# Small attentions: first half of the output projection moved beside the last turning, and the units after it taken by halves of the rows

### Which function is being tuned?

```python
def _mha(xq, xkv, Win, bi, Wout, bout, nh):
    q = (xq @ Win[:, :h] + bi[:h]).reshape(b, sq, nh, hd).transpose(0, 2, 1, 3)
    ...
    probs = jax.nn.softmax(scores, axis=-1)
    ctx = jnp.einsum('bhqk,bhkd->bhqd', probs, v)
    return ctx.transpose(0, 2, 1, 3).reshape(b, sq, h) @ Wout + bout
...
causal_ctx = _mha(hidden_states, hidden_states, ca_Win, ca_bin, ca_Wout, ca_bout, CAUSAL_HEADS)
ctx = ctx * (1.0 - CAUSAL_W) + causal_ctx * CAUSAL_W
meta_ctx = _mha(ctx, ctx, mc_Win, mc_bin, mc_Wout, mc_bout, META_HEADS)
ctx = ctx * (1.0 - META_W) + meta_ctx * META_W
return ctx @ Wo + bo
```

### What does the change do?

`wide_attention` gets `next_weight`. With it, the output of group 0 is moved by ScalarE behind the exps of group 1 (before: by VectorE behind the softmax of group 1). The filler ahead of the last turning has 14 products for 21. Behind the first head's turning TensorE does the k = 0 products of units 0 and 1 of the output projection, behind the second head's those of units 2 and 3. `feature_projection` does only the k = 1 products, without filler before and behind, in the order of row halves (n, m) for (m, n), in banks 2, 3, 0, 1. `mc` starts its first unit when two of four units are mixed, and `out_projection` its first two tiles, in banks 2 and 3.

```diff
-def out_projection(c, use, out_use, feat, chunks, weight, weights, feat_ready, bias, early=()):
+def out_projection(c, use, out_use, feat, chunks, weight, weights, feat_ready, bias, early=(), feat_first=None):
...
-    ring = 4
+
+    ring, first_bank = 4, 2 if feat_first else 0
...
-        for sem, value in feat_ready:
-            pe.wait_ge(sem, value)
         for t in range(TT):
+            for sem, value in {0: feat_first or feat_ready, 2: feat_ready}.get(t, ()):
+                pe.wait_ge(sem, value)
...
+        def beside_turning(pe, h):
+
+            if next_weight is None:
+                return
+            if h == 0:
+                pe.wait_ge(o_moved, 2 * (g0 + 1))
+                early_features(c, pe, next_weight, out, (0, 1))
+            else:
+                pe.wait_ge(shifted, heads * (g0 + 2))
+                early_features(c, pe, next_weight, out, (2, 3))
...
-                        keep_busy(c, pe, UNIT_BANK, 21)
-                    turn(g)
+                        keep_busy(c, pe, UNIT_BANK, 14)
+                    turn(g, beside_turning)
...
+                if more and next_weight is not None:
+                    move_o(g, slot)
...
-                if late_output and last:
-                    outputs = [] if slot == 0 else [(g - 1, 0), (g, 1)]
-                else:
-                    outputs = [(g, slot)]
-                for o in outputs:
-                    move_o(*o)
+                if next_weight is None or g:
+                    move_o(g, slot)
...
+def feature_bank(u):
+
+    return (2, 3, 0, 1)[u]
+
+
+def early_features(c, pe, weight, xin, units):
+
+    for u in units:
+        n, m = divmod(u, DC)
+        pe.matmul(c.psum[:, feature_bank(u), :], weight[:, 0, m * P:(m + 1) * P], xin[:, 0, n * BANK:(n + 1) * BANK],
+                  start=True, stop=False)
...
-        keep_busy(c, pe, 3, 7)
         for sem, value in ready:
             pe.wait_ge(sem, value)
         for u in range(DC * NH):
-            m, n = divmod(u, NH)
-            for k in range(DC):
-                ins = pe.matmul(c.psum[:, u, :], weight[:, k, m * P:(m + 1) * P],
-                                xin[:, k, n * BANK:(n + 1) * BANK], start=(k == 0), stop=(k == DC - 1))
-            ins.then_inc(done, 1)
-        keep_busy(c, pe, 7, 7)
+            n, m = divmod(u, DC)
+            pe.matmul(c.psum[:, feature_bank(u), :], weight[:, 1, m * P:(m + 1) * P], xin[:, 1, n * BANK:(n + 1) * BANK],
+                      start=False, stop=True).then_inc(done, 1)
...
-        None, [(mixed_done, 4)], (10, 8), wide_tiles["mc"])
+        None, [(mixed_done, 4)], (10, 8), wide_tiles["mc"], xin_ready_first=[(mixed_done, DC)],
+        next_weight=w["mc_Wout"])
...
-    stages.append(out_projection(c, norm_use, out_use, k_all, DC, w["Wo"], weights, [(final_done, 4)], bo))
+    stages.append(out_projection(c, norm_use, out_use, k_all, DC, w["Wo"], weights, [(final_done, 4)], bo,
+                                 feat_first=[(final_done, DC)]))
```

More of the change, by code:

```diff
@@ L351, in tensor @@
             for k in range(chunks - 1 if t in early else 0, chunks):
-                ins = pe.matmul(c.psum[:, t % ring, 0:D], feat[:, k, t * P:(t + 1) * P],
+                ins = pe.matmul(c.psum[:, (first_bank + t) % ring, 0:D], feat[:, k, t * P:(t + 1) * P],
                                 weight[:, k, :], start=(k == 0), stop=(k == chunks - 1))
@@ L359, in vector @@
             dve.wait_ge(out_done, TT * out_use + t + 1)
-            dve.tensor_tensor(c.x_tok[:, t, :], c.psum[:, t % ring, 0:D], c.x_tok[:, t, :],
+            dve.tensor_tensor(c.x_tok[:, t, :], c.psum[:, (first_bank + t) % ring, 0:D], c.x_tok[:, t, :],
                               ALU.add).then_inc(x_ready, 1)
@@ L1061, in wide_attention @@
                    scratch_free, first_units, w_tile=None, xin_ready_first=None, banks_free=(), middle=None,
-                   before_last_turn=None, w_pos=None, split=None):
+                   before_last_turn=None, w_pos=None, split=None, next_weight=None):
     s = Stage()
@@ L1084, in wide_attention @@
     unit_dve = 4 if positions else 0
-    late_output = not positions
     v_bias = [c.sb(f"{name}_vb{i}", [P, 1], F32, scope) for i in range(2)]
@@ L1270, in scores, with turn @@
                         ins.then_inc(scores_done, 1)
-        def turn(g):
+        def turn(g, beside=None):
             for h in range(heads):
@@ L1280, in turn @@
                 ins.then_inc(turned, 1)
+                if beside:
+                    beside(pe, h)
         def turned_moved(g):
@@ L1331, in tensor, with output @@
         body(groups // 2 - 1, last=True)
+    def output(g, e):
+        return (out[:, g, :].rearrange("p (q e n) -> p e q n", e=2, n=P)[:, e],
+                c.psum[:, O_BANK + e, :].rearrange("p (q n) -> p q n", n=P))
     def scalar(act, first):
@@ L1358, in move_turned, with move_o @@
                 act.activation(probs_t[h][:], c.psum[:, TURN_BANK + h, :], ACT.Copy).then_inc(pt_moved[h], 1)
+        def move_o(g, slot):
+            act.wait_ge(v_bias_copied, g0 + g + 1)
+            for e in range(2):
+                act.wait_ge(pv_done, 2 * (g0 + g) + e + 1)
+                dst, src = output(g, e)
+                act.activation(dst, src, ACT.Identity, bias=v_bias[slot][:]).then_inc(o_moved, 1)
         def body(pair, last=False):
@@ L1418, in move_o @@
                 dve.wait_ge(pv_done, 2 * (g0 + g) + e + 1)
-                dst = out[:, g, :].rearrange("p (q e n) -> p e q n", e=2, n=P)[:, e]
-                src = c.psum[:, O_BANK + e, :].rearrange("p (q n) -> p q n", n=P)
+                dst, src = output(g, e)
                 dve.tensor_scalar(dst, src, 1.0, v_bias[slot][:], ALU.mult, ALU.add).then_inc(o_moved, 1)
@@ L1778, in scalar @@
             act.wait_ge(done, u + 1)
-            move_act(act, u, c.psum[:, u, :])
+            move_act(act, u, c.psum[:, feature_bank(u), :])
     def vector(dve):
@@ L1914, in second_self_attention @@
         None, [(x_ready, TT * norm_use)], (8, 8), wide_tiles["ca"], banks_free=[(p_moved, 3 * units)],
-        middle=core.start)
+        middle=core.start, next_weight=w["ca_Wout"])
     narrow_scope.close()
```

### What does the profiler show before the change?

The page is one execution under the profiler, slowest core; times in us unless marked ns, Lnnn a source line. Parts: engine busy times, 40 slices in busy tenths (PEclk is TensorE's granted clock), DMA queues, the critical chain, the costliest instruction groups (busy, mean ns, idle before and its releaser), DMA issues.

```text
span 822.1 us, 19592 instructions
## 1 busy us (share of the span) xinstructions
PE 748.5 (91%) x7755; PEld 544.7 (66%) x7755; DVE 547.5 (67%) x1242; ACT 381.3 (46%) x993; POOL 268.2 (33%) x318
## 2 busy tenths in 40 slices
PE   6899999799999997999888999979988799998997
PEld 3688888547877776857746777655454464656876
DVE  5578787643565644599856888867669852357677
ACT  1467766223333331075636777751346632422453
POOL 3746675353211500030026555531023203300451
PEclk9999999999999999999999999999999999998899
DMA  5411022021000201013201111700000000000011
GB/s 163 132 51 40 29 63 94 1 63 47 25 24 24 80 2 52 0 40 88 80 14 40 40 41 40 225 4 1 0 1 2 2 2 1 22 1 1 26 32 52
DMA packets 26050, 33.75 MB, mean 41 GB/s; under 512 B 3809, under 2 KB 17265, under 8 KB 25970
## 3 DMA queue, kind: packets, MB, share of 16 engines
q1 hardware_dynamic: 25970, 32.63, 13.0%
HBM read 31.55 MB, written 1.05 MB: 40 GB/s over the span
## 4 chain that ended last, share of the span: by engine, by line
PE 63%; DVE 15%; ACT 14%; issue 4%; DMA 2%; POOL 1%; SPq 0%; DVEq 0%; ACTq 0%; POOLq 0%
ACT L1p L895 7%; PE psum L1232 5%; PE psum L352 5%; PE psum L72 5%; PE psum L73 4%; PE psum L74 4%; PE psum L1203 3%; PE psum L456 3%; PE psum L823 3%; PE psum L80 3%; PE psum L1873 3%; PE psum L813 3%; PE psum L836 2%; PE psum L1258 2%; PE psum L1217 2%
## 5 line engine op out<-in xcount | busy, mean ns | idle before, releaser
L895 ACT ACTIVATE L0p<-psum,L0nm 128x256 f32<-128x256 f32 x128 | 59.0, 473 | 42.2 <-DVE L0nm L929 42.1
L895 ACT ACTIVATE L1p<-psum,L1nm 128x256 f32<-128x256 f32 x128 | 58.9, 472 | 32.3 <-DVE L1nm L929 32.3
L80 PE MATMUL psum<-ones_bf,identity_bf 128*128 128x512 bf16 x207 | 49.2, 391 | 7.8 <-POOL identity_bf L165 7.8
L929 DVE TENSOR_REDUCE L1nm<-psum 128x1 f32<-128x256 f32 (+1 forms) x96 | 42.9, 503 | 6.0 <-PE psum L813 5.9
L1400 DVE TENSOR_REDUCE a_nm<-psum 128x8 f32<-128x512 f32 x16 | 11.0, 686 | 53.3 <-PE psum L1266 53.3
L929 DVE TENSOR_REDUCE L0nm<-psum 128x1 f32<-128x256 f32 (+1 forms) x96 | 42.9, 503 | 1.4 <-PE psum L813 1.4
L80 PEld LDWEIGHTS psum<-ones_bf,identity_bf 128*128 128x128 bf16 x207 | 20.3, 101 | 32.6 <-DMA half_rows<-in_half_rows 7.8
L2454 DVE SCALAR_TENSOR_TENSOR x_tok<-psum,m_prob,x_tok 128x256 f32<-128x256 f32 x64 | 26.9, 474 | 13.2 <-PE psum L74 13.2
L1232 PEld LDWEIGHTS psum<-ahead_ctx,a_xp 128*128 128x128 f32 x256 | 29.2, 192 | 6.3 <-issue 3.2
L823 PE MATMUL psum<-identity,L0p 128*128 128x128 f32 x256 | 33.2, 273 | 0.0
L823 PE MATMUL psum<-identity,L1p 128*128 128x128 f32 x256 | 33.2, 273 | 0.0
(11 more groups left out here) (334 smaller groups left out, 2262.8 us busy)
## 6 DMA issues: line engine op xcount, KB each, us to landing
L0ctx<-in_ctx SPq DMA_DIRECT2D x16, 256.0 KB, 2.7
ahead_ctx<-in_ctx SPq DMA_DIRECT2D x16, 256.0 KB, 2.7
L1ctx<-in_ctx SPq DMA_DIRECT2D x16, 256.0 KB, 2.6
ahead_ctx<-in_L_attn_w SPq DMA_DIRECT2D x8, 385.5 KB, 3.0
f_raw<-in_w_t SPq DMA_DIRECT2D x8, 256.0 KB, 3.4
x_tok<-in_x SPq DMA_DIRECT2D x2, 512.0 KB, 4.9
a_wo<-in_L_attn_out_kernel SPq DMA_DIRECT2D x1, 1024.0 KB, 7.1
m_up_raw<-in_L_ffn_W SPq DMA_DIRECT2D x8, 128.0 KB, 2.3
```

Of the source, the lines that this page charges most:

```text
L80: pe.matmul(c.psum[:, bank, :].rearrange("p (a n) -> p a n", n=P), c.identity_bf[:], bc(c.ones_bf[:], 1, BANK // P), start=True, stop=True)
L895: ins = act.activation(probs[slot][:, i, :], c.psum[:, i, 0:NKV], ACT.Exp, bias=neg_max[:, slot, i:i + 1], accum_out=row_sum[:, slot, i:i ...
L929: dve.tensor_reduce(neg_max[:, n % 2, low:high], c.psum[:, low:high, 0:NKV], AX.X, ALU.max, negate=True).then_inc(max_done, 1)
```

### How fast was the old version?

| | us |
|---|---|
| median of 3 runs (lowest, highest) | 821.13 (820.73, 824.18) |
| the profiled execution, its own time | 823.91 |
| its span in the profile | 822.1 |
| TensorE busy in the span | 748.5 (91%) |
| VectorE busy | 547.5 (67%) |
| ScalarE busy | 381.3 (46%) |
| 674 to 683 us: TensorE / VectorE / ScalarE busy | 8.24 / 7.27 / 2.45 |
| 683 to 690 us: the same | 7.00 / 2.08 / 2.06 |
| 727 to 735 us: the same | 8.00 / 2.51 / 2.40 |

### What did the forecast say?

The prediction took a chain almost wholly through TensorE and short moves, without transfers, as the bound where the change acts. Gains of 3.6 us behind the first attention and the same behind the second sum to 7.2 us: 814.0 us, range 812.0 to 817.5.

### Did it help?

Faster: a run takes 0.92% less time than it did.

The changed kernel takes 813.3 us (median of 17 runs, 810.95 to 819.59), the kernel before 821.13 us (17 runs, 818.59 to 825.2). The ratio is 0.9908, 95% interval 0.9888 to 0.9928: on 821.13 us that is 7.6 us less (5.9 to 9.2). The profiled execution has a span of 813.1 us, before 822.1.

A forecast was written before the change was run, and what follows sets the result against it.

The forecast's parts named there:

- a sum of 7.2 us: Behind both small attentions: the next stage starts 3.6 us sooner at each, at 687.95 instead of 691.55 behind the first.
- The next stage starts on half of the rows: Behind each small attention: two of four mixed units suffice, so the 1.51 us wait for the last unit's move and mixing goes.
- Half of the projection goes ahead of the values: In each small attention: four of eight projection products, 3.54 us, go early; 1.55 us come back as later values.
- The step that failed: Ahead of the early products: ScalarE moves group 0's output in two pieces of some 0.70 us until 677.7, then they start.
- The way to the other side: Before each projection: 1.5 us idle halves the clock, next 14 us could take twice as long, ending near 842 us; held unlikely.
- The smaller loss of 1 to 3 us by late moves: Late moves cost 1 to 3 us; held likelier than the clock's fall; slower by over 0.5% had chance 0.06.

### Why was the prediction right, and what in it was not?

The time was forecast at 814.0 us by a sum of 7.2 us; measured were 813.3 us and a ratio of 0.9908 (7.6 us less). The traces bear out the sum: the stretch from the last scores of the first small attention to the end of the products with Wo fell from 71.6 to 64.4 us, by 7.25.

**The main cause** is that TensorE reached the next stage 3.44 us sooner behind the first small attention and 3.54 us sooner behind the second. Work and waits left a chain that runs mainly through TensorE, and no other path ended late enough to give the time back. Two things left it, each worth about half.

- *The next stage starts on half of the rows.* It no longer waits for the move and mixing of the last of four parts. Forecast: 1.51 us at each attention. With this part alone added to the kernel before the stretch fell by 3.4 us, and with it alone taken out of the changed kernel it grew by 3.4 us. The forecast had 3.0 us for both places; the rest is that the next stage's first products also took 6.98 and 7.04 us in place of 7.13 and 7.16, and that the wait behind the second attention, `mc`, was 1.60 us.
- *Half of the projection goes ahead of the values.* Forecast: 3.54 us leave the projection and 1.55 us come back as later values. Measured: the projection took 3.70 us in place of 7.08, which is 3.4, and the values ended 11.17 us after the start of the last scores in place of 9.60, which is 1.57 later. The wait from there to the projection fell from 1.62 to 1.50 us. That makes 1.9 us at each attention. The changed kernel with its next stages waiting for all four units, which has this part and not the other, has a stretch of 67.8 us, 3.9 less than the kernel before. With the filler behind the last scores at 21 products again, for 14, the changed kernel lost 1.9 us of this gain in the stretch: once TensorE has useful work up to the values, filler ahead of it delays everything behind.

**The step that failed** is what releases the early products. The prediction said that they wait for ScalarE's two moves of group 0's output, 0.70 us each, until 677.7, and it left out the first head's turning altogether. In the trace of the changed kernel the two moves took 1.25 us together and ended at 675.34 + 1.25 = 676.59. The turning of the first head began at 676.39, after TensorE had waited for VectorE's softmax of that head, and the early products began at 676.88, behind its last transpose (a turning takes 0.44 us, as the second one shows). So the softmax and the turning set their start, and ScalarE was done 0.3 us earlier. The last scores of the changed kernel came 0.83 us earlier than before, which lies in the spread of the six traces (670.91 to 672.23); with that added the start is 677.71, the forecast 677.7. That the two agree is luck: the moves were counted too long, and the turning, which was not counted, ends where they had been expected to end. It matters for the next change: by these rows a faster move of group 0's output would bring nothing here. No run tried it.

**The way to the other side** was a granted clock fallen by half through the bare idle time ahead of the projection. It did not come. TensorE idled for 1.57 us there, and the clock was 1.00 in all windows from 640 to 745 us. The smaller loss of 1 to 3 us by late moves did not come either: the remaining products started 1.50 us behind the values, about as forecast. The kernel before without its filler around the projection idled for 1.5 us at two places of each attention, kept 1.00 too, and took 822.8 us against 823.07 (ratio 0.9991, 0.9963 to 1.0018). The same run answers the other easy reading, that the removed filler was itself the gain: it had covered waits for VectorE and ScalarE, and without it those waits show bare, with the stretch at 71.6 us as before. The Trainium skill, page "TensorE: Matmul & The Clock Gate", section "Loop structure matters more than you think", says that copies of a result out of PSUM by VectorE do not cool TensorE. The trace agrees: behind VectorE's moves the granted clock is 1.00.

**What stays open.** How much of the 3.8 us would remain if VectorE still moved group 0's output was not run. Nor was the kernel before with 14 fillers and nothing else. Its softmax of the second head ends late, by this row of the timeline before:

```profile
678.03 0.69 DVE L1411 TENSOR_TENSOR ca_p<-ca_p,ca_rs 128x512 f32<-128x512 f32 x1
```

From 678.72 a turning (0.44), ScalarE's move of it (0.60) and two short gaps (0.04 and 0.11) lead to about 679.9 for the values, which started at 680.18. So by an estimate the shorter filler alone could bring some 0.3 us at each attention, not the 3.8 us. The total time carries the noise of the other stages: at this interval (5.9 to 9.2 us) it cannot tell 7.2 from 7.6.

### What carries over to other kernels?

An instruction on the chain of waits by name need not be worth its time: filler that ended just when a wait would have ended cost nothing when taken out (ratio 0.9991), but seven more of the same products ahead of useful work, at each of two places, cost 1.9 us in all. To take time from a chain through one engine, open the accumulations whose inputs are early in that engine's idle time, and let the next stage start on the part of its input that comes first; the two added up here, 3.8 and 3.4 us. Count each gain as what leaves the chain less what it pushes back on the same engine, and name the releaser of every moved piece, since a right number can come from a wrong releaser.

### What did the runs show of the hardware beyond that?

The stage behind, the expert layer, runs with a granted clock that differs from one execution to the next, though its code is the same. Executions of the changed kernel alone have mean granted clocks over the whole span from 0.987 (span 817.8 us) to 0.999 (809.8 us). Windows of the kernel before, of the changed kernel, and of the changed kernel with the next stages waiting for all four units (busy us of PE, PEld, DVE, ACT and POOL, then the granted clock):

```profile
752.00:760.00 8.00, 7.84 (x41) 6.95 (x42) 4.48 (x8) 4.09 (x7) 0.00 (x0) 0.75 0.01 2
```

```profile
752.00:760.00 8.00, 7.36 (x32) 6.13 (x33) 4.46 (x20) 3.70 (x7) 2.62 (x3) 0.71 0.00 0
```

```profile
752.00:760.00 8.00, 8.00 (x59) 7.46 (x59) 4.57 (x20) 4.92 (x10) 1.60 (x3) 1.00 0.00 0
```

The first product of this layer starts at 752.16, 744.08 and 748.31 us in these three executions, and from there to the end of the span it is 69.9, 69.0 and 65.9 us. The third kept its full clock up to its last products and was 3 to 4 us shorter. That is why its span of 814.2 us is only 1.1 us above the changed kernel's, though its stretch is 3.4 us longer, and why single executions cannot rank such kernels. At half clock a product of the same shape takes nearly twice as long, as two rows of the changed kernel's chain of waits show (start us, us, what), with the windows that they lie in:

```profile
746.87 0.23 PE psum L72
...
753.59 0.43 PE psum L72
```

```profile
745.00:747.00 2.00, 1.81 (x9) 1.14 (x8) 1.97 (x4) 1.44 (x4) 0.00 (x0) 1.00 0.00 0
...
753.00:755.00 2.00, 2.00 (x6) 1.61 (x5) 1.22 (x7) 0.30 (x2) 0.00 (x0) 0.50 0.00 0
```

The first took 0.23 us at a granted clock of 1.00, which is 2.4 GHz, the second 0.43 us at 0.50, which is 1.2 GHz. The Trainium skill, page "TensorE: Matmul & The Clock Gate", Part 1, has the clock gate at these two levels and none between them. The trace agrees: 0.71 above is the mean of a window that holds both. Ahead of the fall TensorE had stood partly idle through the layer norm (7.79 of 10 us busy from 735 to 745 in the changed kernel). But the third execution was as idle at the same place (7.79 of 10 us from 739 to 749) and its clock did not fall. Why one execution falls and another does not was not tested.
